# Selective scan on eight cores: the scans of two channel tiles joined over two PSUM banks, and the products moved behind their own scans

### Which function is being tuned?

```python
xz = einsum('bhwc,oc->bhwo', x_hwc, in_proj_w);  xin, z = split(xz, 2)     # 192 -> 2 x 384
xact = silu(depthwise_conv3x3(xin) + conv_b)                              # 384 channels
xp = einsum('bld,od->blo', x_flat, x_proj_w)                              # dt_low 12, B 16, C 16
delta = softplus(dt_low @ dt_proj_w.T + dt_proj_b);  A = -exp(A_log)
# for each of 16 states s, along the 2304 pixels t, for 384 channels d:
h[t, d, s] = exp(delta[t, d] * A[d, s]) * h[t-1, d, s] + (delta * u)[t, d] * B[t, s]
y[t, d] = sum_s h[t, d, s] * C[t, s]  + u[t, d] * D[d]
# layer norm over d, times silu(z), out_proj, 1x1 fuse, instance norm, added to x
```

### What was edited?

The decays of tiles 0 and 1 now lie in two neighbouring banks of PSUM so that one view of 770 columns covers them: a reset column, 384 of tile 0, a reset column, 384 of tile 1. The reset columns of the decay hold zero; those of the drive, one more column per tile in `drive` and `hst`, hold the carry of the chunk before, which ScalarE copies there (`place_carry`). One scan runs over the 770 columns; tile 2 keeps its own scan, and its decay now shares the bank of `gather`. VectorE's order in a state is joined scan, scan of tile 2, product of the same state; ScalarE's is decay 0, decay 1, decay 2, other work.

```diff
-        drive = sb("drive", [P, RING, ND, TC])
-        hst = sb("hst", [P, RING, ND, TC])
+        drive = sb("drive", [P, RING, ND, 1 + TC])
+        hst = sb("hst", [P, RING, ND, 1 + TC])
...
-        decay = [far[:, 0, 0:TC], gather[:, ND - 1, P:P + TC], far[:, 1, 0:TC]]
+        decay = [far[:, 0, P:P + TC], far[:, 1, 1:1 + TC], gather[:, ND - 1, P:P + TC]]
+        far_flat = far[:].rearrange("p m b -> p (m b)")[:, P - 1:BANK + 1 + TC]
...
# TensorE, gather_up: ahead of the nine blocks of a state's products
                     if k + 1 < ST:
-                        pe.wait_ge(decayed.sem, decayed.after(m, f"{k + 1}.1"))
+                        pe.wait_ge(decayed.sem, decayed.after(m, f"{k + 1}.2"))
...
# ScalarE
                 if earlier:
-                    act.wait_ge(scanned.sem, scanned.after(earlier[0], f"{earlier[1]}.{m}"))
+                    act.wait_ge(scanned.sem, scanned.after(earlier[0], f"{earlier[1]}.{max(m, 1)}"))
...
+            def place_carry(n, s):
+
+                c, t = (n, s + 3) if s + 3 < ST else (n.shift(1), s + 3 - ST)
+                if not on("S", c) or not c.later():
+                    return
+                act.wait_ge(carried.sem, carried.after(c.shift(-1), f"{t + 1}"))
+                nc.scalar.activation(drive[:, bass.ds(t % RING, 2), 0:2, 0], carry[:, t:t + 2, 0:2], ACT.Copy).then_inc(placed.sem, 1)
...
-                    if O and s == 2:
-                        take_y(n, 0), take_y(n, 1)
                     if nxt:
                         decay_step(n, nxt[0], nxt[1], 0, nxt[2])
+                        decay_step(n, nxt[0], nxt[1], 1, nxt[2])
                     if O and s == 2:
-                        take_y(n, 2)
-                    if nxt:
-                        decay_step(n, nxt[0], nxt[1], 1, nxt[2])
-                    take(n, s, par)
+                        take_y(n, 0), take_y(n, 1), take_y(n, 2)
                     if nxt:
                         decay_step(n, nxt[0], nxt[1], 2, nxt[2])
+                    take(n, s, par)
                     if S and s % 2:
                         take_carry(n, s)
+                        place_carry(n, s)
...
# VectorE
-            def scan(n, s, m):
-
-                dve.wait_ge(decayed.sem, decayed.after(n if s >= AHEAD else n.shift(-1), f"{s}.{m}"))
-                if m == 1 and s >= 3:
+            def scan_far(n, s):
+
+                dve.wait_ge(decayed.sem, decayed.after(n if s >= AHEAD else n.shift(-1), f"{s}.1"))
+                if n.off:
+                    dve.wait_ge(placed.sem, placed.after(n if s >= RING else n.shift(-1), f"{s - s % 2}"))
+                one_row = [v[:, s % RING, 0:2, :].rearrange("p m t -> p (m t)") for v in (hst, drive)]
+                nc.vector.tensor_tensor_scan(one_row[0], far_flat, one_row[1],
+                                             0.0, ALU.mult, ALU.add).then_inc(scanned.sem, 2)
+
+            def scan_near(n, s):
+
+                dve.wait_ge(decayed.sem, decayed.after(n if s >= AHEAD else n.shift(-1), f"{s}.2"))
+                if s >= 3:
                     dve.wait_ge(nine.sem, nine.after(n, f"{s - 3}"))
-                elif m == 1 and n.off:
+                elif n.off:
                     dve.wait_ge(nine.sem, nine.after(n if s else n.shift(-1), f"{ST - 3 + s}"))
-                nc.vector.tensor_tensor_scan(hst[:, s % RING, m, :], decay[m], drive[:, s % RING, m, :],
-                                             carry[:, s, m:m + 1] if n.off else 0.0, ALU.mult, ALU.add).then_inc(scanned.sem, 1)
+                nc.vector.tensor_tensor_scan(hst[:, s % RING, ND - 1, 1:], decay[ND - 1], drive[:, s % RING, ND - 1, 1:],
+                                             carry[:, s, ND - 1:ND] if n.off else 0.0, ALU.mult, ALU.add).then_inc(scanned.sem, 1)
...
                     if S:
-                        scan(n, s, 0)
-                        scan(n, s, 1)
-                        if s >= 1:
-                            scale(n, s - 1)
+                        scan_far(n, s)
...
                     if S:
-                        scan(n, s, ND - 1)
+                        scan_near(n, s)
+                        scale(n, s)
...
-                if S:
-                    scale(n, ST - 1)
```

More of the change, by code:

```diff
@@ L121, in layer0 @@
     ident, fst, sgn = shared.ident, shared.fst, shared.sgn
-    when = {"F": (-2, -2), "X": (-2, NS - 3), "Y": (-1, NS - 3), "A": (-1, NS - 2), "U": (0, NS - 2), "S": (0, NS - 1), "O": (1, NS), "P": (2, NS + 1)}
+    when = {"F": (-2, -2), "X": (-2, NS - 3), "Y": (-1, NS - 3), "A": (-1, NS - 2), "U": (0, NS - 2), "S": (0, NS - 1), "O": (1, NS), "P": (2, NS + 1),
+            "L": (1, NS - 1), "K": (0, NS - 2)}
     ctx = ExitStack()
@@ L207, in layer0 @@
         ln_first, delta_first, drive_first = sem("ln_first"), sem("delta_first"), sem("drive_first")
-        gated_last = sem("gated_last")
+        gated_last, reset_set = sem("gated_last"), sem("reset_set")
         bordered, diag_set, low_ready, half_set = sem("bordered"), sem("diag_set"), sem("low_ready"), sem("half_set")
@@ L247, in layer0 @@
         carried = count("carried", [(f"{s}", "S", 1) for s in range(1, ST, 2)])
+        placed = count("placed", [(f"{s}", "L", 1) for s in range(RING, ST, 2)] + [(f"{s}", "K", 1) for s in range(0, RING, 2)])
         xin_set = count("xin_set", [("0", "X", 1), ("1", "X", 1), ("2", "Y", 1)])
@@ L520, in gather_up @@
                     if k + 1 < ST:
-                        pe.wait_ge(decayed.sem, decayed.after(m, f"{k + 1}.1"))
+                        pe.wait_ge(decayed.sem, decayed.after(m, f"{k + 1}.2"))
                     elif on("A", m):
-                        pe.wait_ge(decayed.sem, decayed.after(m, "0.1"))
+                        pe.wait_ge(decayed.sem, decayed.after(m, "0.2"))
                     else:
-                        pe.wait_ge(scanned.sem, scanned.after(m, f"{k}.1"))
+                        pe.wait_ge(scanned.sem, scanned.after(m, f"{k}.2"))
                 block(src, 8, s).then_inc(nine.sem, 1)
@@ L614, in take_y @@
                 if i == 2 and on("S", n):
-                    act.wait_ge(scanned.sem, scanned.after(n, "2.1"))
+                    act.wait_ge(scanned.sem, scanned.after(n, "2.2"))
                 part = slice(i * BANK, min((i + 1) * BANK, ND * TC))
@@ L706, in decay_step @@
                     act.wait_ge(delta_first, m + 1)
-                    if m == 1:
+                    if m == 2:
                         act.wait_ge(mergedone, ND)
@@ L719, in take_carry @@
                 two = bass.ds((s - 1) % RING, 2)
-                nc.scalar.activation(carry[:, s - 1:s + 1, :], hst[:, two, :, TC - 1], ACT.Copy).then_inc(carried.sem, 1)
+                nc.scalar.activation(carry[:, s - 1:s + 1, :], hst[:, two, :, TC], ACT.Copy).then_inc(carried.sem, 1)
+            def place_carry(n, s):
[4 more added lines that the diff above has]
+                nc.scalar.activation(drive[:, bass.ds(t % RING, 2), 0:2, 0], carry[:, t:t + 2, 0:2], ACT.Copy).then_inc(placed.sem, 1)
             def take(n, s, par):
@@ L829, in _ @@
             nc.gpsimd.memset(hst[:, 0, 0, :], 0.0).then_inc(zeroed, 1)
+            nc.gpsimd.memset(drive[:, :, :, 0], 0.0)
             nc.gpsimd.memset(mhalf[:], -0.5).then_inc(half_set, 1)
@@ L883, in scale_third @@
                     pool.wait_ge(gathered.sem, gathered.after(c.shift(1) if t >= ST - 2 else c, f"{t}"))
-                nc.gpsimd.tensor_tensor(prod[:, slot(n, s), ND - 1], hst[:, s % RING, ND - 1], crow[:, state % RING, :],
+                nc.gpsimd.tensor_tensor(prod[:, slot(n, s), ND - 1], hst[:, s % RING, ND - 1, 1:], crow[:, state % RING, :],
                                         ALU.mult).then_inc(pooled.sem, 1)
@@ L908, in emit @@
                             pool.wait_ge(du_set.sem, du_set.after(n, "x"))
-                        nc.gpsimd.tensor_tensor(drive[:, t % RING], du[:], brow[:, t % RING, :].unsqueeze(1).broadcast_to([P, ND, TC]),
+                        nc.gpsimd.tensor_tensor(drive[:, t % RING, :, 1:], du[:], brow[:, t % RING, :].unsqueeze(1).broadcast_to([P, ND, TC]),
                                                 ALU.mult).then_inc(driven.sem, 2 if state == 1 else 1)
@@ L999, in scale @@
                     dve.wait_ge(gathered.sem, gathered.after(c.shift(1) if t >= ST - 2 else c, f"{t}"))
-                nc.vector.tensor_tensor(prod[:, slot(n, s), 0:2], hst[:, s % RING, 0:2], cps[:, 0:TC].unsqueeze(1).broadcast_to([P, 2, TC]),
+                nc.vector.tensor_tensor(prod[:, slot(n, s), 0:2], hst[:, s % RING, 0:2, 1:], cps[:, 0:TC].unsqueeze(1).broadcast_to([P, 2, TC]),
                                         ALU.mult).then_inc(scaled.sem, 1)
-            def scan(n, s, m):
-                dve.wait_ge(decayed.sem, decayed.after(n if s >= AHEAD else n.shift(-1), f"{s}.{m}"))
-                if m == 1 and s >= 3:
+            def scan_far(n, s):
[8 more added lines that the diff above has]
+                if s >= 3:
```

(11 more changed lines are left out.)

### Where does the old version spend its time?

One profiled execution on the slowest core, in us unless ns is written; L12 is line 12 of the kernel. 1 busy time (PEld: TensorE's weight loads), 2 busy tenths in 40 slices (PEclk: granted clock), 3 DMA queues, 4 the chain that ended last, 5 costly groups with the idle time before them and its releaser, 6 DMA issues. The chain is left out here.

```text
span 703.6 us, 10379 instructions; the slowest of 8 cores (701.3 to 703.6 us)
## 1 busy us (share of the span) xinstructions
PE 620.2 (88%) x3651; PEld 502.2 (71%) x3651; DVE 528.9 (75%) x841; ACT 393.2 (56%) x761; POOL 414.9 (59%) x285
## 2 busy tenths in 40 slices
PE   9997699779977988897775779779999999999998
PEld 6664476448655756674554656579999999999997
DVE  6698999899999999999999997495534334343444
ACT  2767666776787678667856764654234124133143
POOL 3199899779988989898899983397000000000000
PEclk9999889899999999999876578999999999999999
DMA  8257666544433334353445510400000000000000
GB/s 182 58 119 116 108 96 111 92 87 93 113 89 94 91 103 103 69 111 94 161 145 140 133 41 1 95 7 2 1 14 1 14 14 1 14 14 2 14 9 18
DMA packets 38691, 48.64 MB, mean 69 GB/s; under 512 B 7152, under 2 KB 37872, under 8 KB 38384
## 3 DMA queue, kind: packets, MB, share of 16 engines
q1 hardware_dynamic: 35520, 44.36, 28.7%
q10 hardware_dynamic: 3120, 3.62, 1.5%
HBM read 45.90 MB, written 2.06 MB: 68 GB/s over the span
## 5 line engine op out<-in xcount | busy, mean ns | idle before, releaser
L909 POOL TENSOR_TENSOR drive<-du,brow 128x1152 f32<-128x1152 f32 x95 | 252.1, 2654 | 10.3 <-DMA brow<-rows_dram 10.3
L1010 DVE TENSOR_TENSOR_SCAN hst<-far,carry,drive 128x384 f32<-128x384 f32 x160 | 155.0, 1002 | 2.4 <-ACT far L714 2.3
L714 ACT ACTIVATE far<-delta,aneg 128x384 f32<-128x384 f32 x192 | 111.2, 584 | 66.9 <-DVE hst L1010 64.8
L500 PE MATMUL gather<-ident,prod 128*128 128x128 f32 x864 | 127.0, 299 | 8.5 <-ACT gather L714 8.2
L500 PEld LDWEIGHTS gather<-ident,prod 128*128 128x128 f32 x864 | 114.0, 156 | 20.7 <-issue 13.8
L1317 POOL TENSOR_SCALAR trs<-tmv 96x3 f32<-96x3 f32 x16 | 6.8, 423 | 194.1 <-DVE tmv L1682 193.5
L884 POOL TENSOR_TENSOR prod<-hst,crow 128x384 f32<-128x384 f32 x96 | 98.5, 1026 | 32.7 <-DVE hst L1010 16.8
L495 PE MATMUL cps<-low,pick_r 128*128 128x384 f32 x96 | 54.2, 564 | 58.0 <-DVE prod L1000 57.6
L1000 DVE TENSOR_TENSOR prod<-hst,cps 128x768 f32<-128x768 f32 x96 | 89.1, 928 | 4.0 <-issue 2.4
L495 PEld LDWEIGHTS cps<-low,pick_r 128*128 128x128 f32 x96 | 20.0, 208 | 90.9 <-DVE prod L1000 85.6
L1010 DVE TENSOR_TENSOR_SCAN hst<-gather,carry,drive 128x384 f32<-128x384 f32 x80 | 79.7, 996 | 3.0 <-PE gather L500 1.6
(11 more groups left out here) (242 smaller groups left out, 1292.1 us busy)
## 6 DMA issues: line engine op xcount, KB each, us to landing
brow<-rows_dram SPq DMA_DIRECT2D x96, 192.0 KB, 3.4
crow<-crows_dram SPq DMA_DIRECT2D x96, 192.0 KB, 3.6
out_dram<-x_a SPq DMA_DIRECT2D x8, 144.0 KB, 1.8
weights<-wmm_dram ACTq DMA_DIRECT2D x1, 1024.0 KB, 7.3
weights<-wkt_dram ACTq DMA_DIRECT2D x1, 1024.0 KB, 6.8
x_a<-x_dram SPq DMA_DIRECT2D x1, 936.0 KB, 8.5
out_dram<-x_b SPq DMA_DIRECT2D x8, 72.0 KB, 2.0
weights<-wmt_dram ACTq DMA_DIRECT2D x1, 512.0 KB, 6.0
```

Source lines behind the costliest of these rows:

```text
L500: return nc.tensor.matmul(gather_flat[:, bass.ts(b, P)], src[:, b % ND, bass.ts(b // ND, P)], ident[:], is_transpose=True, start=(s == 0 a ...
L714: nc.scalar.activation(decay[m], delta[:, par, m, :], ACT.Exp, scale=aneg[:, m, s:s + 1]).then_inc(decayed.sem, 1)
L909: nc.gpsimd.tensor_tensor(drive[:, t % RING], du[:], brow[:, t % RING, :].unsqueeze(1).broadcast_to([P, ND, TC]), ALU.mult).then_inc(drive ...
L1010: nc.vector.tensor_tensor_scan(hst[:, s % RING, m, :], decay[m], drive[:, s % RING, m, :], carry[:, s, m:m + 1] if n.off else 0.0, ALU.mul ...
```

### How long did it take before?

| what | value |
| --- | --- |
| time, median of 3 | 705.94 us (704.65 to 706.0) |
| profiled execution, span of its slowest core | 703.6 us (the cores 701.3 to 703.6) |
| busy over the span | PE 620.2, DVE 528.9, ACT 393.2, POOL 414.9 us |
| busy in 110 to 400 us, inside the scan loop | DVE 278.5, POOL 265.1, PE 237.1, ACT 212.4 of 290 us |
| granted TensorE clock in 110 to 400 us | 0.91 |
| DMA engines in 110 to 400 us | 0.44 busy, 107 GB/s |

### Did it help?

Run time went up by 6.4%.

The changed kernel takes 751.04 us (four runs, 750.32 to 751.2) against 705.83 us before: a ratio of 1.064, 95% interval 1.0626 to 1.0655. That is slower, as forecast, but by 45 us and not by 14, and outside the range of 703 to 734 us.

A forecast was written before the change was run, and what follows sets the result against it. Where the taps run, a ring over two states was to set 4.35 us a state against TensorE's 3.84: 35 times 0.5 us, 17.5 us lost, about 3.5 us given back, net 14 us more, so 720 us, range 703 to 734 us.

The forecast's parts named there:

- The join saves VectorE's time: Scan loop: one joined scan of 1.70 to 1.85 us replaces two totalling 2.0 us, 16 us saved over 96 states.
- VectorE's time would not be what counts: Scan loop: the 16 us would be gained only if VectorE alone set the pace, and it does not.
- The ring where the taps run: Tap states: a wait cycle over two states sums to 8.7 us, 4.35 us a state against 3.84; 17.5 us lost.
- The lighter states come out about even: States with fillers of 1 to 2 us: no net change, since GpSimd's drive and product also hold them near 3.6 us.
- The clock gives something back: Whole kernel: a better granted clock and the last chunk, without taps, together give back about 3.5 us.
- The strongest other side: Tap states: slack absorbs fillers, spread arrives before near scan ends, 0.1 us a state kept, 696 us; faster had chance 0.16.

### Why the prediction had the direction right and the size wrong

**The cause of the outcome.** The 45 us come mainly from two orders that came with the join: ScalarE's decay of tile 2 ahead of its other work (21.1 us by itself in the kernel before), and the product directly behind its own scans (18.4 us). A smaller part comes from the join itself. Going from the kernel before to the changed one a part at a time:

| step | time, us | added |
| --- | --- | --- |
| kernel before | 705.9 | |
| ScalarE computes decay 2 ahead of its other work | 727.0 | 21.1 |
| tile 2 takes the bank of `gather`, reset columns and the copies of carries into them, transposes behind decay 2 | 724.7 | -2.3 |
| a state's product directly behind its own scans | 743.1 | 18.4 |
| two scans joined into one | 751.0 | 7.9 |

Each line of the table is a measured kernel, but the parts are not independent, and the table is one way through them. The product's move costs 13.2 us in the kernel before and 21.5 us with the join in place. The later start of the transposes, behind decay 2, was not priced by itself for the change: with the bank and the reset columns it adds nothing in the table, and with tile 1 still in the bank of `gather` it added 26.7 us to the kernel with ScalarE's new order. ScalarE's old order cannot be kept in the changed kernel: there, with the transposes behind decay 2, it makes 813.6 us.

Below, a chunk of 16 states is cut in two: the stretch with taps runs from VectorE's start of `du` (state 13) to its start of the layer norm statistics (state 6 of the next chunk), and TensorE does the convolution taps there as fillers between its transposes; the middle is the rest. Times of either are of the third chunk of the loop.

**The join saves VectorE's time: right in size, mostly for another reason.** The forecast was 16 us for 96 states, since a start falls away. The scans of all three tiles were busy for 155.0 + 29.1 + 79.7 + 14.8 = 278.6 us before and 168.4 + 79.6 + 14.9 = 262.9 us after: 15.7 us saved. But with the joined scan cut into two again, and the reset columns kept, the two halves were busy for 172.8 us: the join itself saves 4.4 us. The other 11.3 us come with the reset columns. They replace the carry as a start value, and a scan of 384 columns takes 1.002 us with that operand and 0.940 us without it. Two groups of the page before show this:

```profile
L1010 DVE TENSOR_TENSOR_SCAN hst<-far,carry,drive 128x384 f32<-128x384 f32 x160 | 155.0, 1002 | 2.4 <-ACT far L714 2.3
L1010 DVE TENSOR_TENSOR_SCAN hst<-far,drive 128x384 f32<-128x384 f32 x32 | 29.1, 940 | 2.0 <-ACT far L714 1.9
```

The forecast took two scans of 1.00 us and a start of 0.1 to 0.2 us, which makes 1.80 to 1.90 us for the joined scan and not the 1.70 to 1.85 us that it stated. That 1.754 us lies in the stated estimate is luck.

**VectorE's time would not be what counts: right.** In the middle of a chunk VectorE was busy 27.38 us before and 27.34 us after, while the middle grew from 28.55 to 34.47 us.

**The ring where the taps run: right in mechanism, and close in size.** The forecast was a ring over two states (the scan of tile 2, which is the near scan, decay 2, transposes, fillers, C spread, product, joined scan, near scan) of 4.35 us a state instead of 3.84. The joined scans start 4.38 us apart on average over six tap states (4.48 over seven), and the stretch with taps lost 3.5 us a chunk, as seven states at 0.5 us would. With the product put back by one state, which takes it off the ring, that stretch fell from 41.19 to 38.25 us, near the 37.68 us before: 2.9 of the 3.5 us are the ring's.

**The lighter states come out about even: wrong, and this is the step that failed.** The forecast had the states without tap fillers held near 3.6 us by GpSimd, before and after. In fact the middle of a chunk lost 5.9 us, more than the stretch with taps. GpSimd did not hold it: it was busy 24.82 of 28.55 us before and 23.37 of 34.47 us after. The forecast gave ScalarE's new order no price: it looked at how long the decays take and not at what stands behind them.

In the kernel before, ScalarE does its other work (conversions, silu, softplus) while the last scan of the state runs, and then decay 2. Now decay 2 comes first and waits for that scan, so the other work starts later. With this order alone changed in the kernel before, the second of two silus near the statistics starts 0.92 us behind the start of the statistics instead of 0.26 us ahead of it. At the taps this costs 1.1 us (38.82 us for 37.68). In the middle it costs 5.1 us (33.64 us for 28.55): VectorE waits there for the decays of state 7, which stand behind two silus and two table loads, for a conversion and for the softplus ahead of `delta`. The whole kernel took 727.0 us.

In the changed kernel both orders meet in the middle. These are VectorE's waits there, 6.9 us for 0.9 us before: engine, line, waited for, us in total, times, longest.

```profile
DVE prod L1010 <- issue: 3.8, 2, 2.3
DVE hst L1019 <- ACT far L717: 1.3, 1, 1.3
DVE delta L1089 <- ACT pre L702: 1.1, 1, 1.1
DVE prod L1010 <- DVE hst L1029: 0.7, 1, 0.7
```

So 4.5 us stand ahead of products and 2.4 us are for ScalarE. What the view calls "issue" is by the start times the wait for the C spread: it ends at 299.46 and 309.26 us, and the products start at 299.55 and 309.36. Putting the product back by one state does not give the middle back: it stayed at 33.89 us, with 6.9 us of waits, now all for ScalarE's work. The two causes cover each other there, and their shares of the 5.9 us cannot be told apart by these runs.

The Trainium skill, "ScalarE: Activation LUTs", section "What ACT_TABLE_LOAD costs", gives about 1283 ns for a table load; the trace agrees with 1.28 us.

The timeline of the changed kernel where this wait stands, between the statistics and the next joined scan:

```profile
284.68 1.28 ACT L683 ACT_TABLE_LOAD   x1
...
285.97 1.17 ACT L683 ACTIVATE u<-pre 128x1152 f32<-128x1152 f32 x1
...
287.04 1.15 ACT L688 ACTIVATE sz<-zpre 128x1152 f32<-128x1152 f32 x1
...
288.20 1.28 ACT L690 ACT_TABLE_LOAD   x1
...
289.71 1.07 ACT L717 ACTIVATE far<-delta,aneg 128x384 f32<-128x384 f32 x2
...
291.01 1.76 DVE L1019 TENSOR_TENSOR_SCAN hst<-far,drive 128x770 f32<-128x770 f32 x1 [1.30 <-ACT far L717]
```

In the kernel before, decay 2 of state 6 stands behind the same work, and VectorE, with the last scan of state 6 still to do, waited 0.5 us there.

```profile
260.80 1.92 DVE L1010 TENSOR_TENSOR_SCAN hst<-far,carry,drive 128x384 f32<-128x384 f32 x2 [0.50 <-ACT far L714]
```

**The clock gives something back: wrong in sign.** The forecast had a better granted clock and the last chunk, without taps, give back about 3.5 us. The last chunk gave nothing back: from the last statistics inside the loop to those behind it 43.70 us passed before and 45.92 us after. In the middle stretch the granted clock was 0.94 before and 0.80 after; 2.4 GHz is the upper level and 1.2 GHz the lower, and TensorE had stood still for up to 2.6 us ahead of its transposes there. The two stretches with taps show 1.00 in both kernels. The same projection matmuls show what a lower clock takes: two of 128x480 took 0.97 us in the middle before and 1.81 us after. How much of the 5.9 us that is was not measured by itself. An estimate: the two long product waits of the middle, 3.8 us together, follow a C spread that starts 2.26 and 2.16 us behind the start of the projection matmuls ahead of it, where at the higher clock, in the same kernel, such spreads started 1.24 us (245.67 to 246.91) and 1.00 us (285.31 to 286.31) behind them. That is about 2 us.

**The strongest other side: it did not come.** It had the fillers absorbed by the slack behind the statistics and the step sizes, the C spread there ahead of the near scan's end, and 696 us. VectorE stood idle for 61.4 us ahead of its products instead.

**The join costs, although it saves busy time.** The forecast had it save time wherever VectorE sets the pace. Undone in the changed kernel it gives 7.9 us back, and 4.9 us with the product one state later. The joined scan waits for two decays where the first half waits for one, and decay 0 of the next state cannot start until both tiles are scanned; the wait for decays ahead of these scans was 7.1 us joined and 3.9 us apart, and the wait ahead of the products 61.4 and 51.1 us. That the whole 7.9 us comes this way is argued and not shown.

### What carries over to other kernels?

- When an instruction is merged or moved, list what stands behind each wait it brings on every engine that works in order, not only the engine that is to gain. Here two swapped statements on ScalarE cost 21 us and the product's place 18 us, to save 16 us of VectorE's busy time.
- Ask which part of a change brings the saving. Here 11.3 of the 15.7 us of busy time came with the reset columns and were there with the scans apart too; the join brought 4.4 us of busy time, and the kernel took 7.9 us longer with it.
- A ring over two states can be summed from single durations (4.35 forecast, 4.38 measured). Do this for the light stages as well, with the other work of the engines in it, and not only for the stage that looks heavy.
- A consumer kept one step behind its producer lets the step's other work hide the way through another engine; pulling it up next to its producer takes that away.

### What did the runs show of the hardware?

- A scan's cost by columns, with a constant start value: 0.940 us for 384 columns and 1.754 us for 770, so 2.11 ns a column, and 0.13 us besides. With the carry as start value 384 columns took 1.002 us. A product of VectorE takes 0.928 us for 768 and 1.357 us for 1152 columns, 1.12 ns a column. The Trainium skill, "DVE: opcode table, instruction layouts, handler registers and perf-mode slots", in its paragraph "Feedback", says that the built-in scan runs at half throughput; the trace agrees nearly, with slopes 1.9 to 1.
- One scan read straight across the border of two PSUM banks with nothing added: two scans of 385 columns took 0.941 us each, 1.88 us, and 770 columns 1.754 us, 0.13 us less. In the timeline the gain is smaller, since scans in a row overlap: the scan of tile 2 starts 1.71 us behind the first half (248.71 to 250.42) and 1.67 us behind the joined scan (249.38 to 251.05).
- The granted clock of the middle stretch fell with its idle gaps: 0.94 in the kernel before, 0.90 with ScalarE's order alone, and 0.80 in the changed kernel.
